# Full-height self-attention scores on zero-padded keys, and cross-attention scores for two heads in two row groups

## What was changed

- Self scores: `k_high` (64 rows, two heads' worth on 128) becomes `k_padded`, 128 rows for each head, of which rows 64 to 127 are zero, cleared once by GpSimd. Both products of a head are then 128 rows high, and the dependence on the parity of j is gone.
- The rope table is loaded once (it was loaded in two versions, one times 1/8); the factor 1/8 of the queries is put into ScalarE's bias step.
- Cross scores: the scores of two neighbouring heads are made together, in every second step, with their products alternating between the two heads' row groups and two PSUM banks; the order of the three banks changes.
- Staging: `raw_weights` is gone. The self weights are staged in `x1` and a new 1024-column tile; the cross weights in the memory of `x_prob` and `x_prob_t`, over the projections' weights of self attention, once all query/key projections are done.

```diff
@@ -164,7 +160,7 @@
     wqk_lo = early("wqk_lo", [P, KT, 2048], f32r)
     wv_hi = early("wv_hi", [P, KT, 1024], f32r)
     wv_lo = early("wv_lo", [P, KT, 1024], f32r)
-    tables = early("tables", [P, 2, 3, T])
+    tables = early("tables", [P, 3, T])
     bias_qk = early("bias_qk", [P, 16])
     qk_biased = early("qk_biased", [P, 2, 2, T])
     rotated = early("rotated", [P, 3, 2, T])
...
@@ -172,6 +168,7 @@
     halves = early("halves", [P, 2, 2, 2, GROUPS, T], f32r)
 
 
+    stage = sb("stage", [P, 1024])
     wo_hi = sb("wo_hi", [P, 8, D], f32r)
     wo_lo = sb("wo_lo", [P, 8, D], f32r)
     mask_f = sb("mask_rows", [P, P])
...
@@ -198,7 +195,7 @@
 
     q_stack = sb("q_stack", [P, NJ, GROUPS, T], f32r)
     k_cross = sb("k_cross", [P, NJ, GROUPS, T], f32r)
-    k_high = sb("k_high", [P, NJ // 2, GROUPS, T], f32r)
+    k_padded = sb("k_padded", [P, NJ, GROUPS, T], f32r)
     v_tok = sb("v_tok", [P, TT, H * HD])
     prob = sb("prob", [P, 4, TRI])
     prob_t = sb("prob_t", [P, 4, TRI])
...
@@ -214,7 +211,7 @@
 
 
     flat_prob, flat_prob_t, flat_v = (x[:, :, :].rearrange("p a b -> p (a b)") for x in (prob, prob_t, v_tok))
-    slot = [core.raw[:, 1024 * n:1024 * n + 1024] for n in range(2)]
+    slot = [x1[:, :, :, :].rearrange("p a b c -> p (a b c)"), stage[:, :]]
     staged = slot + [flat_prob[:, 0:1024], flat_prob_t[:, 0:1024], flat_v[:, 0:1024], flat_v[:, 1024:2048]] + slot
     hi_done, lo_by_vector, lo_by_pool = (sem("weights_" + s) for s in ("hi_done", "lo_by_vector", "lo_by_pool"))
     weights = Weights([(src, raw, hi, lo) for (src, hi, lo), raw in zip(parts, staged)],
...
@@ -314,7 +312,7 @@
             sp.dma_start(ident[:, :], t["identity"]).then_inc(ident_loaded, 16)
             for n in range(1, 5):
                 weights.load(sp, n)
-            sp.dma_start(tables[:, :, :, :], t["rope"]).then_inc(tables_loaded, 16)
+            sp.dma_start(tables[:, :, :], t["rope"][:, 1, :, :]).then_inc(tables_loaded, 16)
             weights.load(sp, 5)
             load_x0(1)
             for dst, src in ((mask_f[:, :], t["causal"]), (bias_v[:, :], t["a_b_v"]),
@@ -332,29 +330,28 @@
 
         def move_k(j, ready=None):
 
-            odd, done = j % 2, k_moved[j].sem
+            done = k_moved[j].sem
             rows = slice(32 * j, 32 * j + 32)
             for part in range(2):
                 if ready:
                     sp.wait_ge(*ready[part])
-                k_at = 64 * (1 - (part ^ odd))
+                k_at = 64 * (1 - part)
                 for half in range(2):
                     o = 32 * half
                     sp.dma_start(k_cross[k_at + o:k_at + o + 32, j, :, :].bitcast(f32),
                                  halves[rows, 1, part, half, :, :].bitcast(f32)).then_inc(done, 16)
                     if part == 0:
-                        o += 64 * odd
-                        sp.dma_start(k_high[o:o + 32, j // 2, :, :].bitcast(f32),
+                        sp.dma_start(k_padded[o:o + 32, j, :, :].bitcast(f32),
                                      halves[rows, 1, 0, half, :, :].bitcast(f32)).then_inc(done, 16)
 
         def move_q(j, ready=None):
 
-            odd, done = j % 2, q_moved[j].sem
+            done = q_moved[j].sem
             rows = slice(32 * j, 32 * j + 32)
             for part in range(2):
                 if ready:
                     sp.wait_ge(*ready[part])
-                q_at = 64 * (part ^ odd)
+                q_at = 64 * part
                 for half in range(2):
                     o = 32 * half
                     sp.dma_start(q_stack[q_at + o:q_at + o + 32, j, :, :].bitcast(f32),
...
@@ -414,6 +411,9 @@
                                     ALU.mult, ALU.mult).then_inc(prob_done.sem, 1)
 
         def start():
+            nc.gpsimd.memset(k_padded[64:P, :, :, :].bitcast(f32).rearrange("p a b c -> p (a b c)"),
+                             0.0).then_inc(k_cleared, 1)
+            pool.wait_ge(k_cleared, 1)
             reciprocal_deviation(0)
             pool.wait_ge(ident_loaded, 16)
             nc.gpsimd.tensor_copy(ident_b[:, :], ident[:, :]).then_inc(bf16_made, 1)
...
@@ -452,10 +452,12 @@
             act.wait_ge(qk_ready.sem, qk_ready.after(b, n + 1))
             if n >= 2:
                 act.wait_ge(products_done.sem, products_done.after(b, n - 1))
+            is_key = group(n) >= 4
             for half in range(2):
                 col = 2 * group(n) + half
                 last = nc.scalar.activation(qk_biased[:, n % 2, half, :], pj[n % 2][:, T * half:T * half + T],
-                                            ACT.Identity, bias=bias_qk[:, col:col + 1])
+                                            ACT.Identity, bias=bias_qk[:, col:col + 1],
+                                            scale=1.0 if is_key else HD ** -0.5)
             last.then_inc(qk_biased_done.sem, 1)
 
         def half_hi(b, n):
...
@@ -524,12 +526,14 @@
 
         def start():
             weights.split_hi(nc, act, 0)
+            act.wait_ge(bias_loaded, 16)
+            nc.scalar.mul(bias_qk[:, 0:8], bias_qk[:, 0:8], HD ** -0.5).then_inc(bias_scaled, 1)
             weights.split_hi(nc, act, 1)
             split_xt(0)
             weights.split_hi(nc, act, 2)
             weights.split_hi(nc, act, 3)
             weights.split_hi(nc, act, 4)
-            act.wait_ge(bias_loaded, 16)
+            act.wait_ge(bias_scaled, 1)
             for n in range(7 + HI_LAG):
                 if n < 8:
                     add_bias(0, n)
...
@@ -575,13 +579,13 @@
             dve.wait_ge(qk_biased_done.sem, qk_biased_done.after(b, n + 1))
             if n >= 2:
                 dve.wait_ge(rotated_done.sem, rotated_done.after(b, n - 1))
-            t, s = u // 4, n % 2
-            nc.vector.tensor_tensor(rot_b[:, s, :, :], qk_biased[:, s, ::-1, :], tables[:, t, 1:3, :], ALU.mult)
+            s = n % 2
+            nc.vector.tensor_tensor(rot_b[:, s, :, :], qk_biased[:, s, ::-1, :], tables[:, 1:3, :], ALU.mult)
             if n >= 3:
 
                 dve.wait_ge(half_lo_done.sem, half_lo_done.after(b, n - 2))
             nc.vector.tensor_tensor(rotated[:, n % 3, :, :], qk_biased[:, s, :, :],
-                                    tables[:, t, 0:1, :].to_broadcast([P, 2, T]),
+                                    tables[:, 0:1, :].to_broadcast([P, 2, T]),
                                     ALU.mult).then_inc(products_done.sem, 1)
 
         def half_lo(b, n):
...
@@ -732,7 +736,8 @@
             if h >= 2 or not first:
                 pe.wait_ge(exp_done.sem, exp_done.after(b, h - 1))
             out = s_bank[h % 2]
-            r = slice(64 * (j % 2), 64 * (j % 2) + 64)
+            if h == DIRECT * GROUPS and first:
+                pe.wait_ge(k_cleared, 1)
             for q, keys, at in ((0, P, 0), (1, 2 * P, P)):
                 tok = slice(P * q, P * q + P)
                 if direct:
@@ -743,7 +748,7 @@
                 else:
                     mm(out[:, at:at + keys], q_stack[:, j, g, tok], k_cross[:, j, g, 0:keys],
                        start=True, stop=False)
-                    mm(out[:, at:at + keys], q_stack[r, j, g, tok], k_high[r, j // 2, g, 0:keys],
+                    mm(out[:, at:at + keys], q_stack[:, j, g, tok], k_padded[:, j, g, 0:keys],
                        start=False, stop=False)
                 diag = at + keys - P
                 last = mm(out[:, diag:diag + P], ident_b[:, :], mask_b[:, :], start=False, stop=True)
...
@@ -875,12 +880,15 @@
     sources = [t["c_w_" + n].rearrange("(k p) n -> p k n", p=P) for n in names]
     columns = [src.shape[1] * src.shape[2] for src in sources]
 
-    starts = [sum(columns[:n]) for n in range(3)] + [0]
+    prob = sb("prob", [P, 4, 2 * T])
+    prob_t = sb("prob_t", [P, 4, 2 * T])
+    ctx_in = sb("ctx_in", [P, KT, T])
     wk, wq, wv, wo = halves = [[sb(f"w{n}_{half}", list(src.shape), f32r) for half in ("hi", "lo")]
                                for n, src in zip(names, sources)]
+    staged = [x[:, :, :].rearrange("p a b -> p (a b)")[:, at:at + 1024] for x in (prob, prob_t) for at in (0, 1024)]
     hi_done, lo_done = sem("weights_hi_done"), sem("weights_lo_done")
-    weights = Weights([(src, core.raw[:, at:at + size], hi[:, :, :], lo[:, :, :])
-                       for src, at, size, (hi, lo) in zip(sources, starts, columns, halves)],
+    weights = Weights([(src, raw[:, 0:size], hi[:, :, :], lo[:, :, :])
+                       for src, raw, size, (hi, lo) in zip(sources, staged, columns, halves)],
                       [sem(f"weights_loaded_{n}") for n in names], [(hi_done, n + 1) for n in range(4)],
                       [(lo_done, n + 1) for n in range(4)])
     signs = sb("signs", [P, 2])
...
-    prob_t = sb("prob_t", [P, 4, 2 * T])
     yt = [sb("yt_hi", [P, NG, T], f32r), sb("yt_lo", [P, NG, T], f32r)]
 
 
     pj, t_bank, y_bank, o_bank = core.pair[0], core.turned, core.y, core.out
-    score_banks = core.score + [core.pair[1]]
```

(75 more changed lines are left out.)

## What the kernel has to compute

```python
def attn(x, W_in, b_in, W_out, b_out):          # 16 heads of 64, causal
    proj = x @ W_in.T + b_in
    q, k, v = ...                               # (b, 16, t, 64) each
    q, k = _rope(q, sin, cos), _rope(k, sin, cos)
    att = jnp.einsum('bhqd,bhkd->bhqk', q, k) / np.sqrt(64)
    att = jax.nn.softmax(jnp.where(mask, att, -jnp.inf), axis=-1)
    y = jnp.einsum('bhqk,bhkd->bhqd', att, v)
    return y.transpose(0, 2, 1, 3).reshape(b, t, 1024) @ W_out.T + b_out

def xattn(query, context, ...):                 # 16 heads of 16
    Q, K, V = proj(query, Wq, bq), proj(context, Wk, bk), proj(context, Wv, bv)
    attn = jax.nn.softmax(jnp.einsum('bhqd,bhkd->bhqk', Q, K) / sqrt(16), axis=-1)
    ctx = jnp.einsum('bhqk,bhkd->bhqd', attn, V)
    return ctx.transpose(0, 2, 1, 3).reshape(B, S, 256) @ Wo.T + bo

x = x + attn(layernorm(x), ...)
x = x + xattn(layernorm(x), ctx, ...)
x = x + ffn(layernorm(x), ...)                  # 256 -> 1024, depthwise conv of 3, SiLU, 1024 -> 256
```

## Where the time went without the edit

| | |
|---|---|
| time, median of 3 runs | 272.78 us (269.38 to 273.09) |
| profiled execution, its own time | 269.22 us |
| its span, slowest core; all cores | 267.1 us; 263.2 to 267.1 us |
| busy share of the span | PE 89%, DVE 72%, ACT 57%, POOL 49% |
| waits of PE between 60 and 232 us, in sum | 2.5 us |
| granted clock, 52 to 87 us; 87 to 215 us | 0.88; 1.00 of full speed |
| GpSimd memset of 128x1024 (`x_v_tok`) | 0.95 us |
| GpSimd's first use by the work, after the two small memsets | at 5.36 us, waiting for DVE |
| PE's first projection | at 11.37 us |

### Its profile

How to read it: one execution, slowest core, us unless ns; L and a number is a source line. 1 busy time by engine, 2 the same in 40 slices (tenths; PEclk the granted TensorE clock), 3 DMA queues, 4 the chain that set the end, 5 groups by cost and what they waited for, 6 DMA issues and landing times. The chain is left out here.

```text
span 267.1 us, 4732 instructions; the slowest of 8 cores (263.2 to 267.1 us)
## 1 busy us (share of the span) xinstructions
PE 237.1 (89%) x1572; PEld 185.0 (69%) x1572; DVE 193.1 (72%) x390; ACT 152.6 (57%) x444; POOL 131.3 (49%) x211
## 2 busy tenths in 40 slices
PE   0977599999999999999999999999999999969273
PEld 0966477888887777667778777767766565958162
DVE  1649999547999763675664776554568787899976
ACT  3456447538876755766655586696668673644000
POOL 1047444245777542643544375465968555105321
PEclk9999977759999999999999999999999999999869
DMA  6993025898005685860000028000000000000002
GB/s 190 251 314 114 0 58 128 191 203 210 4 0 118 142 207 127 222 146 11 0 0 4 0 12 281 27 0 2 1 2 1 0 2 0 0 2 0 0 2 79
DMA packets 11495, 20.39 MB, mean 76 GB/s; under 512 B 2704, under 2 KB 7568, under 8 KB 11472
## 3 DMA queue, kind: packets, MB, share of 16 engines
q1 hardware_dynamic: 11472, 20.10, 29.8%
HBM read 10.39 MB, written 0.52 MB: 41 GB/s over the span
## 5 line engine op out<-in xcount | busy, mean ns | idle before, releaser
L1030 POOL TENSOR_SCALAR x_prob<-x_prob,x_rden 128x256 f32<-128x256 f32 x64 | 30.9, 495 | 26.2 <-DVE x_rden L1217 25.6
L411 POOL TENSOR_SCALAR s_prob<-s_prob,s_rden 128x128 f32<-128x128 f32 x32 | 18.1, 564 | 33.6 <-DVE s_rden L615 33.6
L403 POOL TENSOR_TENSOR s_rotated<-s_rotated,s_rot_b 128x512 f32<-128x512 f32 x16 | 22.8, 1425 | 19.5 <-DVE s_rotated L583 11.1
L606 DVE TENSOR_REDUCE s_nmax<-score 128x3 f32<-128x384 f32 x32 | 17.6, 550 | 12.0 <-PE score L749 11.9
L671 PE MATMUL pair<-s_xt_hi,s_wqk_hi 128*128 128x256 f32 x64 | 20.8, 325 | 5.0 <-ACT s_qk_biased L457 4.9
L1125 ACT ACTIVATE x_prob<-score,x_nmax 128x256 f32<-128x256 f32 x44 | 20.6, 480 | 5.9 <-DVE x_nmax L1212 5.7
L1351 PE MATMUL turned<-ident,x_prob 128*128 128x128 f32 x128 | 20.6, 285 | 0.7 <-ACT x_prob_t L1118 0.5
L746 PE MATMUL score<-s_k_high,s_q_stack 64*128 64x128 f32 (+1 forms) x56 | 20.4, 364 | 0.0
L672 PE MATMUL pair<-s_xt_lo,s_wqk_hi 128*128 128x256 f32 x64 | 19.3, 301 | 0.0
L673 PE MATMUL pair<-s_xt_hi,s_wqk_lo 128*128 128x256 f32 x64 | 19.2, 299 | 0.0
L583 DVE TENSOR_TENSOR s_rotated<-s_qk_biased,s_tables 128x512 f32<-128x512 f32 x16 | 18.8, 1173 | 0.0
(11 more groups left out here) (227 smaller groups left out, 744.1 us busy)
## 6 DMA issues: line engine op xcount, KB each, us to landing
s_k_cross<-s_halves SPq DMA_DIRECT2D x28, 128.0 KB, 2.4
s_q_stack<-s_halves SPq DMA_DIRECT2D x28, 128.0 KB, 2.4
f_w_in<-f_w SPq DMA_DIRECT2D x2, 1024.0 KB, 8.6
s_k_high<-s_halves SPq DMA_DIRECT2D x14, 128.0 KB, 2.4
raw_weights<-a_w_qk SPq DMA_DIRECT2D x2, 512.0 KB, 5.0
s_v_tok<-a_w_v SPq DMA_DIRECT2D x2, 512.0 KB, 12.1
raw_weights<-a_w_o SPq DMA_DIRECT2D x2, 512.0 KB, 11.6
s_tables<-rope SPq DMA_DIRECT2D x1, 768.0 KB, 13.3
```

The lines of the kernel that those rows point to most:

```text
L403: nc.gpsimd.tensor_tensor(rotated[:, n % 3, :, :], rotated[:, n % 3, :, :], rot_b[:, n % 2, :, :], ALU.add).then_inc(rotated_done.sem, 1)
L411: nc.gpsimd.tensor_scalar(pr[:, 0:P], pr[:, 0:P], rden[:, h % 4, 0:1], 1.0, ALU.mult, ALU.mult)
L606: nc.vector.tensor_reduce(nmax3[:, t % 4, :], s_bank[t % 2][:, 0:TRI].rearrange("p (n k) -> p n k", k=P), axis=AX.X, op=ALU.max, negate=Tr ...
L1030: last = nc.gpsimd.tensor_scalar(pr, pr, rden[:, h % 4, q:q + 1], 1.0, ALU.mult, ALU.mult)
```

## Forecast, written ahead of the run

The prediction took the tensor engine to set the time in both attention stages. Self scores saving 14 us and cross scores 6 us made 20 us, of which about 11 us would be kept: 261 us, between 254 and 269 us.

## On the chip

The edit saved 3.9% of the run time.

The changed kernel takes 258.89 us (median), the kernel before 270.23 us; the ratio is 0.961, with a 95% interval of 0.957 to 0.964. In some executions, of either kernel, the cores of one die show a lower granted clock and the time is longer; the ratios of all runs here are taken without them.

What follows compares the result with a forecast made beforehand.

Steps and rivals of the forecast that it cites:

- A self head falls from 1.12 to about 0.6 us: Self scores: a head's six matmuls, 1.12 us, estimated at 0.6 us with all products at full height.
- 14 us from 28 such heads: Self scores: 0.5 us less on each of the 28 heads off the direct path, 14 us.
- VectorE gives some back: Self attention: VectorE, busy 29.49 of 35 us in the first stretch, makes a faster tensor engine wait; no separate size.
- Cross scores give 6 us, 8 if row groups overlap: Cross scores: 3 us from halved height changes over 16 pairs, 8 us if row groups overlap; 6 us taken.
- one more exponential: Cross attention: a pair of cross scores must wait for one more exponential, giving back some gain; no separate size.
- The memset ends before GpSimd's first use: GpSimd: clearing four times the columns of the 0.95 us memset takes 3.8 us, over before its first use.
- Cross weights come later, still ahead of their splits: Cross weight loads: they come later but still ahead of their splits; no time put to it.
- I keep about 11 of 20 us: Whole kernel: of 20 us saved, some is lost to VectorE and exponential waits; about 11 us stays.
- The way to the other side: Cross attention: height changes cost 13 us, self gain cut to 8 us, ending at 278 us; slower had chance 0.04.

## Afterwards

### Why the prediction was right, and which of its steps was not

The forecast was 261 us, 254 to 269, faster, 11 us off a time of 272.78; measured were 258.89 us against 270.23, 10.6 us less by the ratio. Total and direction came out, but not by the sum that was written down: that the errors of its terms cancelled is luck.

The cause of the outcome, in the main: the scores of two cross heads, whose 32 rows lie in different row groups, run at the same time. That took 7.7 us out of the cross stage (87.7 to 80.0 us on every core; with one head at a time put back it was 87.7 again). The other part, self scores with all products of the same height (the number of rows they use), is worth 7.5 us of the self stage: with two of the cross weights loaded early the stage took 75.75 us, and with the second product then set back to 64 rows 83.25 us, on the cores whose clock didn't fall. But only 1.1 us of it was seen, because the same change moved the load of the cross weights into the queue of the self moves, and that cost 6.4 us (82.15 us as changed, 75.75 with two of the weights loaded early). 7.7 + 7.5 - 6.4 = 8.8 of the 10.6 us; of the rest, 0.7 us lies ahead of the first self product, and what remains isn't traced to a cause.

- **"A self head falls from 1.12 to about 0.6 us"**: right. The trace shows 0.60 us; with only the second product set back to 64 rows it was 1.12 again. The time isn't in the product of 64 rows, but in the steps around it: 0.31 us from its start to the mask's product, against 0.12 us at full height. The Trainium skill ("TensorEngine Tiling (Array Packing)", Key Properties) says that changing the tiling mode drains the engine, while changing only the tile doesn't; the trace agrees with the first half by these 0.31 against 0.12 us, and with the second by the cross pair, whose products in two row groups both start at 185.65 us.
- **"14 us from 28 such heads"**: PE did have 14 us less to do (0.5 us on each head: 1.12 to 0.60, or 1.2 to 0.7 behind a transpose), and with 10.4 us in cross attention that comes close to the 24.7 us by which its busy time fell. But the stage gives only 7.5 of the 14. In the first batch entry VectorE was already full, so most of it had to come from the second entry: on core 4 the first entry's 12 such heads took 41.0 us before and 39.4 us with two weights early, the second entry's 16 took 41.7 and 36.0 us. Busy time by stretch on core 4 before (span, then PE, PEld, VectorE, ScalarE, GpSimd, each with its count, then clock and DMA):

```profile
60.00:70.00 10.00, 10.00 (x77) 7.97 (x77) 9.93 (x16) 8.26 (x26) 8.18 (x9) 1.00 0.60 153
70.00:80.00 10.00, 10.00 (x76) 8.30 (x75) 9.90 (x19) 7.61 (x25) 7.87 (x9) 1.00 0.12 27
```

  and with the two weights early, same core:

```profile
60.00:70.00 10.00, 9.38 (x83) 8.13 (x80) 9.93 (x17) 7.49 (x25) 8.18 (x9) 1.00 0.47 127
70.00:80.00 10.00, 8.98 (x70) 7.54 (x69) 9.90 (x18) 7.28 (x24) 7.87 (x9) 1.00 0.11 24
```

  VectorE's 9.93 and 9.90 of 10 us don't move; PE's 10.00 became 9.38 and 8.98. "VectorE gives some back" was the right mechanism, and between 60 and 80 us it took back all. PE's waits for self exponentials rose from 0.8 to 5.3 us.
- **"Cross scores give 6 us, 8 if row groups overlap"**: they overlap, two heads take 0.67 us, what one took. The forecast had 0.8 us for such a pair, though its own steps, four of 0.12 us and 0.2 us for the heights, give 0.68, and it took 6 us as a middle between overlap and none. PE had 16 x 0.65 = 10.4 us less to do, the stage kept 7.7; new waits for the cross exponentials (2.5 and 0.8 us) are of the size of the difference, the "one more exponential" of the forecast. Whether the products of the two heads alternate doesn't matter: with one head's four products behind the other's the stage took the same 80.0 us.
- **"The memset ends before GpSimd's first use"**: right, it took 3.51 us from 0.91, was over at 4.42 us, and GpSimd's first use came at 5.13.
- **"Cross weights come later, still ahead of their splits"**: this step failed, and the forecast put no time to it. On core 1 the load was issued at 99.71 us, behind 0.6 us of queue for each of the moves, and landed at 104.35, while ScalarE had been standing in front of the cast (the first half of the split) for 6.00 us, with the next exponentials behind it. PE's longest wait for them was 2.2 to 5.7 us by core, and on seven cores the granted clock fell after it, on core 7 to 0.50 for five microseconds. Putting the loads one index earlier only moved the wait to the moves (up to 5.8 us, same kernel time); taking two of them out of this stretch, to 63 us, gave 252.80 us, 0.935 of before instead of 0.961.
- **"I keep about 11 of 20 us"**: 10.6 were kept, for another reason. PE had 24.4 us less to do (14 + 10.4), not 20. VectorE and the exponentials, to which the forecast put down the whole loss, took 6.5 us of it in self attention (14 - 7.5) and 2.7 in cross attention, about the 9 us forecast; the late load, which the forecast had at nothing, took 6.4 us more.
- **The way to the other side**, a height change at each product when row groups alternate, didn't occur: with the two heads' products alternating the pair took 0.67 us in all, for eight products.

The falling clock is the smaller part of what the late load cost. Core 3, with a shorter wait and no fall, was 4.6 us shorter than core 7; the same step of work took 3.38 us on core 7 at a granted clock of 0.53 and 1.94 us on core 3 at 1.00, so the fall alone explains about 1.4 of them, by this estimate. Left open: why the wait differs so much by core.

### To carry to other kernels

Read the cost of a small product from the starts of its neighbours, not from its own duration: here a product of another height was paid at its edges, and zero rows that made all heights equal were cheaper (0.60 against 1.12 us a head). When a change frees memory by moving a load, follow the load through its queue: what is issued ahead of it, which engine's program stands in front of its use, and what is behind that engine. Here 7.5 us saved in the self stage were almost hidden by 6.4 us for one load that stood in front of the exponentials.

### What the runs showed of the hardware that was not expected

- Products of 32 rows in two row groups and two banks ran at the same time even where all four of one head stood ahead of the other's in the program: starts at 186.25 and 186.27 us (the second head's first product before the first head's second at 186.48), 0.69 us for eight products. The Trainium skill ("TensorE: Matmul & The Clock Gate", The mechanism) says that matmuls start and end strictly in program order; for the starts this trace shows otherwise, and the stage time, 80.0 us in both orders, fits that. The ends are modelled in the profile and show nothing on it.
- With the second product of a query block at 64 rows, the steps into and out of it (keys of 256 columns) took 0.30 + 0.31 us from start to start, against 0.21 + 0.12 us with both products at full height.
